# A whole product of W_out in layer 0's attention stage, W1's slices one at a time, and a new order of scaling and maximum on VectorE

**Trace summary.** One profiled execution on the slowest core, in us unless ns is written; L12 is line 12 of the kernel. 1 busy time (PEld: TensorE's weight loads), 2 busy tenths in 40 slices (PEclk: granted clock), 3 DMA queues, 4 the chain that ended last, 5 costly groups with the idle time before them and its releaser, 6 DMA issues.

```text
span 2299.9 us, 29064 instructions; the slowest of 8 cores (2287.1 to 2299.9 us)
## 1 busy us (share of the span) xinstructions
PE 2007.0 (87%) x9556; PEld 872.5 (38%) x9744; DVE 931.8 (41%) x1529; ACT 707.4 (31%) x1259; POOL 465.7 (20%) x748
## 2 busy tenths in 40 slices
PE   4999999999977777599999999935877499999998
PEld 1334444444432333244444444412333244444443
DVE  3403557822225667232222244434775332222355
ACT  2321224333335655331222111114554222212222
POOL 3412400000010132341001311010122341100355
PEclk9999999999989988799999999967997799999999
DMA  9644705573327888958514545567897939520555
GB/s 167 119 51 74 197 15 72 87 108 55 55 49 130 188 196 186 160 102 110 76 29 75 143 122 121 108 132 135 191 195 178 172 91 130 74 24 19 174 210 183
DMA packets 417529, 270.34 MB, mean 118 GB/s; under 512 B 291620, under 2 KB 373798, under 8 KB 417384
## 3 DMA queue, kind: packets, MB, share of 16 engines
q1 hardware_dynamic: 324168, 187.97, 34.9%
q0 software_dynamic: 92064, 76.31, 23.8%
q10 hardware_dynamic: 1152, 4.19, 0.6%
HBM read 212.33 MB, written 54.53 MB: 116 GB/s over the span
## 4 chain that ended last, share of the span: by engine, by line
PE 73%; DMA 8%; issue 6%; DVE 5%; ACT 4%; POOL 3%; SPq 1%; ACTq 0%; DVEq 0%; POOLq 0%
PE P L1460 24%; PE P L1569 14%; PE P L950 10%; DMA PT<-PB 5%; PE P L660 5%; PE P L633 4%; PE P L1143 3%; PE P L1593 3%; PE P L845 2%; DVE AM L1173 2%; DMA NTT<-NB 2%; ACT PB L1247 1%; PE P L857 1%; PE P L1123 1%; PE P L1109 1%
## 5 line engine op out<-in xcount | busy, mean ns | idle before, releaser
L1460 PE MATMUL P<-NTT,W 128*128 128x512 bf16 x2697 | 601.9, 383 | 20.8 <-DMA W<-w1ag 16.1
L1460 PEld LDWEIGHTS P<-NTT,W 128*128 128x128 bf16 x2752 | 270.7, 99 | 349.2 <-issue 31.2
L1494 DVE SCALAR_TENSOR_TENSOR PR<-P,CF,GE 128x512 bf16<-128x512 f32 (+1 forms) x176 | 131.9, 750 | 469.8 <-ACT GE L1477 462.0
L1569 PE MATMUL P<-W,PR 128*128 128x512 bf16 (+1 forms) x1380 | 316.1, 380 | 1.9 <-issue 0.2
L1477 ACT ACTIVATE GE<-P,CF 128x512 bf16<-128x512 f32 x168 | 115.4, 687 | 456.6 <-PE P L1460 456.6
L1247 ACT ACTIVATE PB<-P,AM 128x640 bf16<-128x640 f32 (+4 forms) x256 | 183.5, 722 | 218.8 <-DVE ARZ L1181 129.1
L950 PE MATMUL P<-NTT,WH 128*128 128x512 bf16 x1003 | 220.1, 379 | 1.9 <-ACT V L877 0.8
L1173 DVE TENSOR_REDUCE AM<-P 128x2 f32<-128x1280 f32 (+4 forms) x128 | 168.9, 1320 | 125.5 <-PE P L1083 78.9
L1569 PEld LDWEIGHTS P<-W,PR 128*128 128x128 bf16 (+1 forms) x1408 | 133.3, 98 | 185.2 <-issue 38.4
L1335 POOL TENSOR_SCALAR NTT<-NTT,CF 128x128 bf16<-128x128 bf16 x256 | 112.9, 460 | 170.6 <-DMA NTT<-Y 170.6
L950 PEld LDWEIGHTS P<-NTT,WH 128*128 128x128 bf16 x1024 | 100.1, 98 | 121.9 <-issue 1.3
(11 more groups left out here) (162 smaller groups left out, 2156.4 us busy)
## 6 DMA issues: line engine op xcount, KB each, us to landing
W<-w1ag POOLq DMA_DIRECT2D x42, 512.0 KB, 10.3
X<-x SPq DMA_DIRECT2D x32, 512.0 KB, 6.1
XR<-XE SPq DMA_DIRECT2D x32, 512.0 KB, 3.1
XG<-XR SPq DMA_DIRECT2D x32, 512.0 KB, 4.9
W<-w2p POOLq DMA_DIRECT2D x22, 512.0 KB, 12.3
X<-x POOLq DMA_DIRECT2D x16, 512.0 KB, 5.3
WH<-whs POOLq DMA_DIRECT2D x16, 512.0 KB, 8.6
SD<-SO SPq DMA_DIRECT2D x32, 256.0 KB, 3.1
```

The lines of the kernel that those rows point to most:

```text
L1460: i = e.matmul(self.P[:, p + j, :], self.W1[m % 7][:, k, j * 128:(j + 1) * 128], self.NTT[:, k, c * 512:(c + 1) * 512], start=(k == 0), st ...
L1494: e.scalar_tensor_tensor(self.PR[c][r, m, :], self.P[r, p, :], self.CF[r, col:col + 1], self.GE[n % 4][r, :], op0=ALU.add, op1=ALU.mult).t ...
L1569: i = e.matmul(self.P[:, b0 + hh, :], self.PR[t // 4][r, m, (t % 4) * 128:(t % 4 + 1) * 128], self.W2[r, m, hh * 512:(hh + 1) * 512], star ...
```

**Timings so far.**

| what | before |
|---|---|
| time, median of 3 (lowest, highest) | 2297.16 us (2295.32, 2298.51) |
| profiled execution: its own time | 2301.68 us |
| its span, slowest core (fastest core) | 2299.9 us (2287.1) |
| TensorE busy | 2007.0 us, 87% |
| VectorE, ScalarE, GpSimd busy | 931.8, 707.4, 465.7 us |
| 675 to 740 us (layer 0, mostly w = 0): TensorE busy, granted clock | 38.80 of 65 us, 0.82 |
| 850 to 975 us (layer 0, later steps and tail) | 81.75 of 125 us, 0.78 |
| 1500 to 1570 us (layer 1, w = 0) | 21.31 of 70 us, 0.61 |
| 1680 to 1800 us (layer 1, later steps) | 88.60 of 120 us, 0.86 |
| first and last maximum of the attention stages | 675.4 and 1795.4 us |
| W_hidden's matmuls, 128x512 | 1003 recorded in 220.1 busy us |
| longest wait of TensorE on the bias row (BOR), layer 0 | 12.0 us |

**Reference program.**

```python
x  = L0_attn_x                                   # (8, 2048, 1024) f32
xn = layernorm(x)
# branch s: gated unit scaled by a sum over a softmax, then W_out
normed = layernorm(xn) * ln_g + ln_b
v, gate = split(silu(normed @ W_hidden + b_hidden))   # 2048 each
qk = silu(normed @ W_qk + b_qk)
q, k = qk * os_gamma[0] + os_beta[0], qk * os_gamma[1] + os_beta[1]
attn = softmax(einsum('bid,biD->bdD', q, k) / seq_len)
s = (v * sum(attn, -1) * gate) @ W_out + b_out + xn
# branch g: two transformer layers on xn
y = xn
for l in (0, 1):
    q, k, v = split(shift_token(y) @ wqkv[l])         # 8 heads of 64
    q, k = rotary(l2norm(q) * qs), rotary(l2norm(k) * ks)
    o = softmax(masked(q @ k.T)) @ v     # windows of 512 rows, each sees itself and the one before
    y = y + o @ wo[l]
    h = layernorm(shift_token(y)) * lg + lb
    a, g = split(h @ w1[l] + b1[l])                   # 2730 each
    y = y + (a * gelu(g)) @ w2[l] + b2[l]
return x + s * silu(y)
```

**Patch.** The whole product with W_out runs in layer 0's attention: 16 groups in the first 14 steps, 16 in the 44 steps behind them; layer 1's attention has none, and the second half of VG neither leaves nor returns. SO, OT, the tables, BOR and two of W1's slots move in SBUF to make room, and W2's tile is cut into 11. The bias row is loaded in W_hidden's stage, wo after the first 16 groups. W1's slices are loaded one at a time at given places of the plan, and W1's first groups take four slices in turn over two, then three, column blocks. In VectorE's plan the scaling of step i stands ahead of the maximum of step i + 1.

```diff
-        self.VGD = dr("VGD", [128, 16, 1024], BF16)
...
+        self.TAB = [[at(f"TAB{l}{j}", [128, NT, 2, DH], BF16, (4, 100)[l] + 4 * j)
+                     for j in range(2)] for l in range(2)]
         self.NTT = at("NTT", [128, DT, N], BF16, 12)
...
+        self.BOR = [at(f"BOR{j}", [1, D], BF16, (187.5, 98)[j]) for j in range(2)]
 
...
-        self.OT = [at(f"OT{j}", [128, 4, 512], BF16, 100 + 4 * j) for j in range(2)]
+        self.SO = [at(f"SO{j}", [128, 512], F32, (183.5, 185.5, 96)[j]) for j in range(3)]
+        self.OT = [at(f"OT{j}", [128, 4, 512], BF16, 4 + 4 * j) for j in range(2)]
 
         self.W1 = [at(f"W1_{j}", [128, DT, 256], BF16, o)
-                   for j, o in enumerate((4, 8, 44, 48, 52, 56, 60))]
-        self.W2 = at("W2", [128, KH, D], BF16, 64)
+                   for j, o in enumerate((100, 104, 44, 48, 52, 56, 60))]
+
+        self.W2 = [at(f"W2_{j}", [128, 2, D], BF16, 64 + 4 * j if j < 9 else 4 * j - 32)
+                   for j in range(11)]
...
-        self.X0 = [at(f"X0{j}", [128, D], F32, (4, 8, 56)[j]) for j in range(3)]
+        self.X0 = [at(f"X0{j}", [128, D], F32, (100, 104, 56)[j]) for j in range(3)]
...
-        fills = [(0, 0), (1, 0)] + [(t, 1) for t in range(8)] + \
-            [(t, 0) for t in range(2, 8)]
-        units = [(g, u) for g in fills for u in range(4)]
-        fill_from = (1, 12)[l]
-        nfill_steps = 61 - fill_from
+
+        fills = [(t, hh) for hh in (0, 1) for t in range(8, 16)] + \
+            [(t, hh) for hh in (1, 0) for t in range(8)]
+        units = [(g, u) for g in fills for u in range(4)] if l == 0 else []
         done = 0
         for i in range(66):
             pos = 0.2
             if i in wo_at:
                 pe.append((i + pos, "wo", wo_at[i]))
-                pos += 0.1
-
-            want = len(units) * (i + 1 - fill_from) / nfill_steps
-            while done < len(units) and i >= fill_from and done < want:
+                pos += 0.05
+            want = 64 * (i + 1) / 14 if i < 14 else 64 + 64 * (i - 13) / 44
+            while done < min(len(units), want):
                 pe.append((i + pos, "fill", units[done]))
-                pos += 0.1
+                pos += 0.05
                 done += 1
...
-            dve += [(i + 0.3, "max", i), (i + 1.32, "norm", i)]
+            dve += [(i + 0.3, "max", i), (i + 1.25, "norm", i)]
...
-        e.wait_ge(S("vg_made"), 64)
-        self.load_wo(e, 0)
+            if m == 6:
+                self.load_bor(e, 0)
...
+    def load_bor(self, e, j):
+        e.dma_start(out=self.BOR[j][:], in_=self.h["bout_row"]
+                    ).then_inc(self.S("bor_in"), 16)
...
-    def sp_hidden(self, e):
-        S = self.S
-        for m in range(16):
-            e.wait_ge(S("vg_made"), 4 * m + 4)
-            e.dma_start(out=self.VGD[:, m, :], in_=self.VG[1][:, m, :]
-                        ).then_inc(S("vgd_st"), 16)
...
-                    e.wait_ge(S("bor_in"), 16 * (l + 1))
+                    phase = self.nfill[l][g[0]] // 16
+                    e.wait_ge(S("bor_in"), 16 * (phase + 1))
+                    e.wait_ge(S("vg_made"), 64)
                     if hh == 0:
-                        e.wait_ge(S("woh_in"), 16 * (l + 1))
+                        e.wait_ge(S("woh_in"), 16)
                     else:
-                        e.wait_ge(S("woh2_in"), 128 * (l + 1))
-                    if l == 1:
-                        e.wait_ge(S("vg_back"), 16 * 8)
-                    e.matmul(bank, self.ONE1[:], self.BOR[:, hh * 512:(hh + 1) * 512],
+                        e.wait_ge(S("woh2_in"), 128)
+                    e.matmul(bank, self.ONE1[:],
+                             self.BOR[phase][:, hh * 512:(hh + 1) * 512],
                              start=True, stop=False)
                 for k in range(4 * u, 4 * u + 4):
-                    m = e.matmul(bank, self.VG[0][:, k, t * 128:(t + 1) * 128],
+                    m = e.matmul(bank, self.VG[t // 8][:, k, (t % 8) * 128:
+                                                       (t % 8 + 1) * 128],
                                  self.WOH[:, k, :] if hh == 0
                                  else self.WOH2[:, k // 2, k % 2, :],
                                  start=False, stop=(k == 15))
...
-        if l == 1:
-
-            e.wait_ge(S("vgd_st"), 256)
-            e.wait_ge(S("x2_add"), 16)
-            e.wait_ge(S("sq_made"), 32)
-            e.wait_ge(S("v_mm"), 32)
-            for s in range(2):
-                e.wait_ge(S(f"xb_st{s}"), 384)
-            for s in range(3):
-                e.wait_ge(S(f"xg_st{s}"), 16 * (6, 5, 5)[s])
-            for s in range(2):
-                e.wait_ge(S(f"tq{s}"), 256)
-            for j in range(8):
-                e.dma_start(out=self.VG[0][:, 2 * j:2 * j + 2, :],
-                            in_=self.VGD[:, 2 * j:2 * j + 2, :]
-                            ).then_inc(S("vg_back"), 16)
...
-                if n >= 2:
+                if n > 16:
+                    e.wait_ge(S("so_st2"), 16 * (n - 16))
+                elif 2 <= n < 16:
                     e.wait_ge(S(f"so_st{n % 2}"), 16 * (n // 2))
-                e.activation(self.SO[n % 2][:], P[:, self.bank[l][("fill", g)], :],
+                e.activation(self.SO[n % 2 if n < 16 else 2][:], P[:, self.bank[l][("fill", g)], :],
                              AF.Identity).then_inc(S("so_ev"), 1)
...
-                if t == 8:
-                    e.wait_ge(S("f_mm"), 16 * l + 10)
+                if t == 8 and l == 0:
+                    e.wait_ge(S("f_mm"), 24)
...
     def pool_att(self, e, l):
         S = self.S
-        e.wait_ge(S("qr_made"), 16 * (l + 1))
-        e.dma_start(out=self.BOR[:], in_=self.h["bout_row"]).then_inc(S("bor_in"), 16)
         if l == 0:
-            e.wait_ge(S("vgd_st"), 256)
             e.wait_ge(S("h_mm"), 64)
+            self.load_woh2(e)
+            e.wait_ge(S("f_mm"), 16)
+            self.load_bor(e, 1)
+            for s in range(2):
+                e.wait_ge(S(f"so_st{s}"), 128)
+            self.load_wo(e, 0)
         else:
             e.wait_ge(S("v_mm"), 32)
             e.wait_ge(S("xb_made"), 32)
+            for s in range(3):
+                e.wait_ge(S(f"xg_st{s}"), 16 * (6, 5, 5)[s])
             for s in range(2):
                 e.wait_ge(S(f"xb_st{s}"), 384)
-        self.load_woh2(e)
+                e.wait_ge(S(f"tq{s}"), 256)
+
+        w1_at = ((30, 40, 58.5, 59.5, 64, 67, 70), [16 + 6 * m for m in range(7)])[l]
         w1 = 0
         for when, what, g in self.att[l]["pool"]:
             if what == "gain":
@@ -1351,15 +1343,13 @@
                 e.wait_ge(S("rstdn"), n + 1)
                 e.tensor_tensor(self.NMR[:, s:s + 1], self.VE2[:, s:s + 1],
                                 self.RS1[:, s:s + 1], op=ALU.mult).then_inc(S("nmr"), 1)
-            if when > 45 and w1 == 0:
-                self.load_w1(e, l, 0)
-                w1 = 1
-            if when > 61 and w1 == 1:
-
-                e.wait_ge(S("f_mm"), 16 * (l + 1))
-                for m in range(1, 7):
-                    self.load_w1(e, l, m)
-                w1 = 2
+            while w1 < 7 and when > w1_at[w1]:
+                if l == 0 and w1 == 2:
+
+                    e.wait_ge(S("f_mm"), 32)
+                self.load_w1(e, l, w1)
+                w1 += 1
+        assert w1 == 7
...
             t = g
+            if t == 0:
+                e.wait_ge(S("f_mm"), 16)
             if t == 15:
-                for s in range(2):
-                    e.wait_ge(S(f"so_st{s}"), 128 * (l + 1))
+                e.wait_ge(S("so_st2"), 256)
+                e.wait_ge(S("f_mm"), 32)
...
-            r0 = (8 * l + t) * 128
-            e.dma_start(out=self.SD[r0:r0 + 128, hh * 512:(hh + 1) * 512],
-                        in_=self.SO[n % 2][:]).then_inc(S(f"so_st{n % 2}"), 16)
+            s = n % 2 if n < 16 else 2
+            e.dma_start(out=self.SD[t * 128:(t + 1) * 128, hh * 512:(hh + 1) * 512],
+                        in_=self.SO[s][:]).then_inc(S(f"so_st{s}"), 16)
...
     def w1_order(self):
 
 
-        return [(m, c) for c in range(4) for m in range(5)] + \
+        return [(m, c) for m in range(4) for c in range(2)] + \
+            [(m, 2) for m in range(4)] + [(4, c) for c in range(3)] + \
+            [(m, 3) for m in range(5)] + \
             [(m, c) for m in range(5, 18) for c in range(4)] + \
             [(m, c) for c in range(4) for m in range(18, KH)]
...
         if n == 0:
-            e.wait_ge(S("f_mm"), 16 * (l + 1))
...
-        if n == 10:
+        if n == 8:
...
+        e.wait_ge(S("so_st2"), 256)
```

More of the change, by code:

```diff
@@ L190, in memory @@
         self.QS = at("QS", [128, 2, 2, 64], F32, 206.75)
-        self.TABC = at("TABC", [128, NT, 2, DH], BF16, 4)
-        self.TABS = at("TABS", [128, NT, 2, DH], BF16, 8)
+        self.TAB = [[at(f"TAB{l}{j}", [128, NT, 2, DH], BF16, (4, 100)[l] + 4 * j)
+                     for j in range(2)] for l in range(2)]
```

(37 more changed lines are left out.)

**After the run.** The kernel now needs 1.2% more time.

The changed kernel takes 2326.48 us, median of 4 (2322.67 to 2326.79), against 2297.84 us before (2295.32 to 2302.05): ratio 1.012, 95% interval 1.0106 to 1.0134. It is slower by 28.6 us. Its profiled span is 2321.1 us, 21.2 us above the 2299.9 of before.

The account below looks back on a forecast made before the run. The loop of maximum, exponentials and score buffer was taken to bound both attention stages. 38 + 9 - 25 - 16 - 10 = -4, with an earlier start (5) and shorter W1 wait (3) -12: 2285 us, range 2258 to 2320.

Parts of the forecast that it names:

- The new order of scaling and maximum: Wide attention steps of both layers: a closed chain of 4.5 us a step, adding about 30 us in layer 0, 9 in layer 1.
- Layer 0's narrow steps: First 14 steps of layer 0: twelve more product groups, about 48 us, cost 8 us, with 26 of 65 us idle.
- Layer 0's wide steps: Layer 0's 48 wide steps: about 30 us added by the chain; the other four product groups fit under the 4.5 us steps.
- The gains of layer 1 and of the tails: Layer 1's narrow steps save 25 us; after the last scores, 16 saved in layer 1, 10 plus 3 in layer 0.
- The stretch ahead of layer 1's attention: Between layer 0's W2 and layer 1's first scores: layer 1's attention starts earlier, worth 5 us.
- The strongest rival: Layer 1: TensorE stays at clock 0.50, steps and tail return nothing, 2325 us; slower by over 0.2% had chance 0.36.

**Why the prediction was wrong.**

The prediction was 2285 us, with "faster" the likelier side; 2326.48 us was measured, slower by 28.6 us. The kernel is slower because of the new order of scaling and maximum, which costs 55 us and which the prediction did price as a mechanism. The step of the sum that failed is another: the product moved into layer 0's narrow steps (first window, up to 512 keys) was put at 8 us and cost 28.7.

- **The new order of scaling and maximum: mechanism right, and it is the main cause of the outcome.** In the new order VectorE must wait for both exponentials of step i before it may start the maximum of step i + 1, and ScalarE waits for that maximum. With the old order put back into the changed kernel, the ratio to the kernel before is 0.988 instead of 1.012: the order costs 55 us (51 by the profiled spans), and the rest of the change makes the kernel about 27 us faster. The order alone, in the kernel before, gives 1.0212 (2351.13 us). VectorE's waits for exponentials ahead of the reciprocal rise from 2.7 us to 62.0 us there in layer 0's wide steps. The estimate of 4.5 us a step from durations was close: layer 1's wide steps (640 keys) take 214.5 / 48 = 4.5 us in the changed kernel. There VectorE waits 40 times for exponentials ahead of the reciprocal, 68.9 us in sum, and with the old order 7 times, 22.2 us.
- **Its price was set against the wrong pace.** It was compared only with the pace of the kernel before: +9 us in layer 1 (216 us less the 205 that it names would be 11). But layer 1 loses its product in the same change, and without the new order those steps take 187.8 us, so the order costs 26.7 us there, and another 9.2 in the narrow steps, of gains that would have come. As a forecast of the stage, +9 against +11.9 measured, the step held.
- **Layer 0's narrow steps: the step of the sum that failed.** Twelve more groups of the product, 48 us of TensorE, were to cost 8 us beside 26 us of idle time. They cost 28.7 (55.4 to 84.1). Even with every idle microsecond filled, 48 - 26 = 22 us remain, and the 12.0 us wait for the bias row is part of the 26 and cannot be taken off again; how the prediction came from 22 to 8 it does not say. The 48 itself held (12 x 17 matmuls at 0.22 us are 45): TensorE is busy 78.11 us there instead of 30.58, 47.5 more. But only 18.8 us of it went into idle time, and TensorE's work became the bound. With half of the early matmuls left out these steps take 69.2 us, so at least 14.9 us of the 28.7 are TensorE's work. The order has no part in it: with the old one put back they take 86.7 us.
- **Layer 0's wide steps: under-sized.** The other four groups were held to fit under the slower steps, at no price beside the 30 us of the chain; 38.9 were measured. With the old order these steps take 221.2 us against 194.6 in the kernel before, so the denser product, its single result buffer and the loads beside it cost 26.6 us by themselves, while TensorE is busy 166.52 - 148.19 = 18.3 us longer. Which of them makes the remaining 8 was not separated; ScalarE's waits for transposes rose there from 2.2 to 25.0 us, which points at the DMA traffic. The two causes overlap, and do not add: the order alone in the kernel before also makes it 221.2 us, 26.6 more, and both together 38.9.
- **The gains of layer 1 and of the tails (from the last scores to W2): right.** Narrow steps -24.9 us (predicted -25), tail -20.4 (-16), layer 0's tail -11.6 (-13 in two terms). With W1's loads and first groups put back as before, the tails go back by 8.7 and 18.4 us; the spread loads themselves cost 8.6 and 5.0 us in the wide steps, which no term held. The stretch ahead of layer 1's attention, forecast 5 us shorter, was 0.5 shorter.
- **The strongest rival named 2325 us for the wrong reason.** It held that layer 1's low granted clock would eat the gains; that its number lies near the measured time is luck. The clock was low, 0.50 in the narrow steps and 0.61 in the wide ones, and the gains came. No instruction of TensorE lies on the chain that repeats every 4.32 us in the wide steps, and with the old order alone put back they shrank by 26.7 us at a clock of 0.69. With the new order alone in the kernel before they took 219.9 us at a clock of 0.86, against 214.5 at 0.61 in the changed kernel: the clock did not set their pace. The Trainium skill, page "TensorE: Matmul & The Clock Gate", section "Part 1: The HAM clock gate", gives TensorE two clock levels, 1.2 and 2.4 GHz. The trace agrees as far as it goes: layer 1's narrow steps sit at 0.50 of the full clock, the lower level, with TensorE busy 16.09 of 46 us, and wo's matmuls of 128x512 in its wide steps have a median of 634 ns where W1's have 379.

The sum of the misses is 20.7 us (narrow steps, layer 0) + 8.9 (wide, layer 0) + 4.5 (start) + 2.9 (wide, layer 1) + 1.4 - 4.4 (tails), 34 us; the forecast was -12 and the profiled spans differ by +21.

The Trainium skill, page "TensorE: Matmul & The Clock Gate", table at its head, says that VectorE and ScalarE take their instructions strictly first in, first out. The trace agrees: in layer 1's wide steps of the changed kernel VectorE sat idle for 1.37 us ahead of the reciprocal at 1739.42 us while the scores of the next maximum were there: the last of their matmuls had started at 1735.94 us. In such an engine's queue a plan's order is itself a dependence.

**What to carry to other kernels.**

In a two-buffer loop that passes between two in-order engines, write down each engine's order for two steps and follow the waits: if engine A's work on step i + 1 stands behind its finishing work on step i, the loop time is the sum of both engines' parts and not the larger. Price work moved into a stage against that stage's idle time once, waits included. Price a new limit against what the rest of the change would have reached, and not only against the pace before.

**What the runs showed of the hardware.**

Loads spread over the attention steps delay the small transposes. In layer 0's wide steps of the changed kernel, with four of W1's slices loaded in between, the waits for them are

```profile
ACT PB L1230 <- DMA PT<-PB: 11.7, 4, 6.8
...
PE P L1106 <- DMA PT<-PB: 10.3, 1, 10.3
```

and with one slice loaded in these steps and the others behind them:

```profile
ACT PB L1230 <- DMA PT<-PB: 4.7, 1, 4.7
...
PE P L1106 <- DMA PT<-PB: 1.4, 2, 1.1
```

The longest two of the changed kernel end at 986.2 us, behind two loads issued at 969.7. With the old order put back, where the chain no longer binds, the waits for transposes are ScalarE's longest in layer 1: 40.4 us at a DMA share of 1.00. That they are the next limit there is likely, but no run tried it.

TensorE's clock fell where the product left, without setting the pace. Layer 1's wide steps ran at 0.61, with 129.89 busy of 215 us, against 0.88 and 156.14 of 203 in the kernel before, and with the old order put back they were 26.7 us shorter at 0.69. Whether they would be shorter still at the full clock was not tried.
